# Reordering the set-up, the value products and the factor expansion of a retention stage

## The diff under test

On VectorE the masks of the queries and the slot destinations are computed ahead of the last two tiles' embedding sums instead of behind all of them, and the first pair's normed copies for the projections (`xn`) come ahead of those for the residual (`x`). On TensorE, in each period, the second value product of pair p - 1 goes behind the projections of queries and keys, where the first value product of pair p joins it; the second scores follow them and the variances follow the scores; the turning of the next normed rows goes ahead of the factor expansion. On ScalarE the queries' eviction goes ahead of the squares, and the keys' ahead of the deviations as before. On VectorE the reciprocal goes between the two halves of the second masking.

```diff
--- before.py
+++ after.py
@@ -615,15 +615,13 @@
             def stage2(p):
                 if live(p + 1):
                     turned(p + 1)
+                    queries(p + 1)
                 if live(p - 1):
                     squares(p - 1)
                 if live(p + 1):
-                    queries(p + 1)
+                    keys(p + 1)
                 if live(p - 1):
                     deviations(p - 1)
-                if live(p + 1):
-                    keys(p + 1)
-                if live(p - 1):
                     factors_turned(p - 1)
                 if live(p + 1):
                     gates(p + 1)
@@ -900,26 +898,26 @@
             def stage2(p):
                 if live(p):
                     scores(p, 0)
-                if live(p - 1):
-                    retain(p - 1, 1)
                 if live(p + 1):
                     queries(p + 1)
                     keys(p + 1)
                 if live(p - 1):
+                    retain(p - 1, 1)
+                if live(p):
+                    retain(p, 0)
+                    scores(p, 1)
+                if live(p - 1):
                     variances(p - 1)
-                if live(p):
-                    scores(p, 1)
-                    retain(p, 0)
                 if live(p + 1):
                     gates(p + 1)
                 if live(p - 1):
                     turn_factors(p - 1)
                 if live(p + 1):
                     values(p + 1)
+                if live(p + 2):
+                    turn_norm(p + 2)
                 if live(p - 1):
                     expand_factors(p - 1)
-                if live(p + 2):
-                    turn_norm(p + 2)
 
 
             def turn(dst, src, p):
@@ -1157,15 +1155,15 @@
                 dve.tensor_tensor(h[0:TP, t, :], bank[u][0:TP, 0:D], pos[:, :], ALU.add).then_inc(S["h_ready"], 1)
                 dve.wait_ge(S["h_ready"], t + 1)
                 dve.bn_stats(st[:, t, :], h[0:TP, t, :]).then_inc(S["h_stats"], 1)
-            pairs(dve, 0, NPAIR, embedded)
-
-
-            dve.wait_ge(S["norms_ready"], 1)
-            dve.wait_ge(S["weights"], 16 * (len(weights) + len(consts)))
-
             def normed(t):
+                x0_normed(t)
+                xn_normed(t)
+
+            def x0_normed(t):
                 dve.tensor_scalar(x[0:TP, t, 0:D], h[0:TP, t, :], rs[:, MEAN, t:t + 1], rs[:, RSTD, t:t + 1],
                                   ALU.subtract, ALU.mult).then_inc(S["x0_ready"], 1)
+
+            def xn_normed(t):
                 if t >= 2:
                     dve.wait_ge(S["xnT_done"], t // 2)
                 dve.tensor_scalar(xn[t % 2], h[0:TP, t, :], rs[:, MEAN, t:t + 1], rs[:, BOTH, t:t + 1],
@@ -1212,11 +1210,11 @@
                 dve.tensor_copy(bvc[:, 1, :], bvc[:, 0, :]).then_inc(S["prep"], 1)
                 dve.wait_ge(S["prep"], 6)
 
-            def decay_scores(p, u):
+            def decay_scores(p, u, groups=range(4)):
                 t = 2 * p + u
-                if p > 0:
+                if p > 0 and groups[0] == 0:
                     dve.wait_ge(S["av_done"], t - 1)
-                for r in range(4):
+                for r in groups:
                     dve.wait_ge(S["scores_done"], 4 * t + r + 1)
                     dve.tensor_tensor(ss[u][:, r, :, :], bank[r][0:TP, 0:4 * TP].rearrange("p (a b) -> p a b", a=4),
                                       decay[:, r, :, :], ALU.mult).then_inc(S["mask_done"], 1)
@@ -1241,12 +1239,14 @@
                 if live(p + 2):
                     normed(2 * p + 4)
                     normed(2 * p + 5)
-                if live(p - 1):
-                    factors_inverted(p - 1)
                 if p == -1:
                     centre_values()
                 if live(p):
-                    decay_scores(p, 1)
+                    decay_scores(p, 1, range(2))
+                if live(p - 1):
+                    factors_inverted(p - 1)
+                if live(p):
+                    decay_scores(p, 1, range(2, 4))
                 if live(p + 1):
                     values(p + 1)
                 if live(p - 1):
@@ -1433,9 +1433,18 @@
                 if has(s, -1):
                     choose_experts(s - 1)
                     choice_kept(s - 1)
+            pairs(dve, 0, NPAIR - 1, embedded)
+            dve.wait_ge(S["weights"], 16 * (len(weights) + len(consts)))
             mask_queries()
+            embedded(NT - 2, 0)
             destinations()
-            for p in range(-2, NPAIR - 1):
+            embedded(NT - 1, 1)
+            dve.wait_ge(S["norms_ready"], 1)
+            for t in range(2):
+                xn_normed(t)
+            for t in range(2):
+                x0_normed(t)
+            for p in range(-1, NPAIR - 1):
                 if 2 * p + 4 <= FIRST < 2 * p + 6:
                     dve.wait_ge(S["norms_ready"], 2)
                 stage2(p)
```

## The program it belongs to

```python
h = concat([cls, patches @ W + b], axis=1)          # (64, 37, 256)
z = layernorm(h); xn = _ln(z, norm1_w, norm1_b)
q, k, v = heads(xn @ wq + bq), heads(xn @ wk + bk), heads(xn @ wv + bv)
scores = einsum('bhnd,bhmd->bhnm', q, k) * hd ** -0.5
ret = einsum('bhnm,bhmd->bhnd', scores * Dmat, v)
gn = (ret - mean(ret)) / sqrt(var(ret) + EPS) * gn_w + gn_b   # per head
a = z + (silu(xn @ wg + bg) * gn) @ wo + bo
u, g = split(_ln(a, norm2_w, norm2_b) @ w_in + b_in, 2)
h = h + a + (silu(u) * g) @ w_out + b_out
x = layernorm(h)
h = h + silu(x @ sgT) * (x @ suT) @ sdT + routed_experts(x)   # top 4 of 8 groups, top 6 of 64
```

## Baseline

| | |
|---|---|
| median of three runs | 768.39 us |
| profiled execution, its own time | 768.0 us |
| its span | 766.1 us |
| TensorE (PE) busy | 731.9 us, 96% |
| weight loads (PEld) busy | 643.0 us, 84% |
| VectorE (DVE) busy | 419.3 us, 55% |
| ScalarE (ACT) busy | 345.1 us, 45% |
| GpSimd (POOL) busy | 349.7 us, 46% |
| mean granted TensorE clock | 0.982 |
| share of TensorE in the chain that ended last | 81% |

### One profiled run, no edit

How to read it: one execution, slowest core, us unless ns; L and a number is a source line. 1 busy time by engine, 2 the same in 40 slices (tenths; PEclk the granted TensorE clock), 3 DMA queues, 4 the chain that set the end, 5 groups by cost and what they waited for, 6 DMA issues and landing times.

```text
span 766.1 us, 16719 instructions
## 1 busy us (share of the span) xinstructions
PE 731.9 (96%) x5250; PEld 643.0 (84%) x5250; DVE 419.3 (55%) x1527; ACT 345.1 (45%) x862; POOL 349.7 (46%) x397
## 2 busy tenths in 40 slices
PE   5997999999979999999999999999999999999986
PEld 3885888888858888888887889999999999999764
DVE  0334566666554778877755545454444434444487
ACT  0001453535433554454443256666666666666200
POOL 1006521212000177777777536666666656666300
PEclk8999999999989999999988999999999999999999
DMA  5789923232200022222223376677785755564597
GB/s 180 227 278 261 273 78 99 83 96 87 71 1 1 0 89 90 89 89 95 92 101 107 119 227 187 187 228 207 215 267 173 211 158 164 171 175 119 211 418 288
DMA packets 78826, 119.00 MB, mean 155 GB/s; under 512 B 13708, under 2 KB 61845, under 8 KB 78742
## 3 DMA queue, kind: packets, MB, share of 16 engines
q1 hardware_dynamic: 33968, 58.17, 23.4%
q10 hardware_dynamic: 31046, 29.55, 14.0%
q0 software_dynamic: 13728, 30.24, 11.1%
HBM read 126.21 MB, written 54.92 MB: 236 GB/s over the span
## 4 chain that ended last, share of the span: by engine, by line
PE 81%; DVE 5%; DMA 5%; issue 4%; POOL 3%; ACT 1%; SPq 0%; ACTq 0%; DVEq 0%; POOLq 0%
PE bank L775 74%; PE bank L1088 4%; DMA W<-y_tok 3%; POOL y_tok L550 2%; PE bank L930 1%; DMA W<-in_b_tok 1%; PE bank L814 1%; DMA W<-in_cls 1%; DMA y_tok<-W 1%; DVE W L1559 1%; DVE W L1554 0%; DVE W L1552 0%; POOL x_slots L527 0%; DVE W L1556 0%; POOL W L516 0%
## 5 line engine op out<-in xcount | busy, mean ns | idle before, releaser
L775 PE MATMUL bank<-W 128*128 128x128 f32 (+9 forms) x4759 | 707.3, 324 | 21.5 <-DVE W L1157 4.6
L775 PEld LDWEIGHTS bank<-W 128*128 128x128 f32 (+5 forms) x4759 | 602.0, 176 | 104.6 <-issue 23.7
L550 POOL DMA_INDIRECT y_tok<-W x174 | 170.7, 981 | 110.2 <-issue 80.9
L527 POOL DMA_INDIRECT x_slots<-W x114 | 115.3, 1011 | 41.7 <-issue 31.3
L1508 DVE TENSOR_TENSOR W<-bank,W 128x128 f32<-128x128 f32 x174 | 50.7, 292 | 136.0 <-ACT W L738 135.6
L746 ACT ACTIVATE W<-bank,W 128x256 f32<-128x256 f32 x174 | 82.4, 474 | 90.5 <-PE bank L775 68.8
L1088 PE MATMUL bank<-W 128*128 128x128 f32 x348 | 66.7, 273 | 1.2 <-issue 1.2
L732 ACT ACTIVATE W<-bank 128x256 f32<-128x256 f32 x174 | 66.7, 384 | 0.6 <-PE bank L1088 0.6
L1221 DVE TENSOR_TENSOR W<-bank,W 111x444 f32<-111x444 f32 x88 | 48.3, 612 | 11.8 <-PE bank L775 11.8
L664 ACT ACTIVATE W<-bank,W 128x256 f32<-128x256 f32 (+3 forms) x60 | 27.4, 456 | 57.5 <-PE bank L775 56.6
L507 POOL TENSOR_TENSOR W<-W 111x256 f32<-111x256 f32 x22 | 15.8, 718 | 81.9 <-DVE W L1167 81.9
(11 more groups left out here) (155 smaller groups left out, 484.6 us busy)
## 6 DMA issues: line engine op xcount, KB each, us to landing
W<-in_moe SPq DMA_DIRECT2D x174, 384.0 KB
W<-x_slots ACTq DMA_DIRECT2D x166, 137.0 KB, 2.4
W<-y_tok SPq DMA_DIRECT2D x18, 768.0 KB, 10.6
x_slots<-W SPq DMA_DIRECT2D x1, 8768.0 KB, 33.5
W<-in_patches SPq DMA_DIRECT2D x20, 333.0 KB, 5.9
y_tok<-W POOLq DMA_INDIRECT x174
x_rows<-W SPq DMA_DIRECT2D x22, 111.0 KB
h_rows<-W SPq DMA_DIRECT2D x22, 111.0 KB
```

Source lines behind the costliest of these rows:

```text
L527: pool.indirect_dma_start(x_slots, bass.IndirectOffsetOnAxis(ap=slot_i[0:n, t, k:k + 1], axis=0), x[0:n, t, :], None, bounds_check=NE * CA ...
L550: pool.indirect_dma_start(y_tok, bass.IndirectOffsetOnAxis(ap=idx_y[:, b // 2 % EXTRA, b % 2:b % 2 + 1], axis=0), ys[b % YRING], None, bou ...
L775: return pe.matmul(out_, lhsT, rhs, start=start, stop=stop)
```

## On the chip

The edit saved 0.74% of the run time.

The changed kernel takes 764.88 us, the median of seven runs, against 769.84 us for the kernel before in the same rounds. The ratio is 0.9926 with a 95% interval of 0.9906 to 0.9946, so the gain is 0.74%, about 5.7 us of 769.84 (4.2 to 7.2); the two medians themselves differ by 4.96 us.

A forecast was written before the change was run, and what follows sets the result against it. The prediction took TensorE to set the pace in the retention stage and to bound the later stages too. From 768.4 us it took off 2.3, 0.4 and 1.0, giving 764.7 us, range 761.5 to 767.5.

The forecast's parts named there:

- The gap: Ahead of the first projection: masks and destinations moved into idle time, needed copies first, so the first transposition starts 2.3 us earlier.
- The clock: In the first projections: a shorter gap may let TensorE's clock stay up, returning 0.4 us of 1.2 us.
- The periods: In the retention stage: two adjoining value products save one change of shape, 0.1 us in each of ten periods, 1.0 us together.
- The feared wait: In each of ten periods: variances to turning come too late, TensorE waits some 0.7 us, giving 773 us; slower 0.09.

## Afterwards

### Why the forecast of 764.7 us held, and which of its terms did not

The forecast had three terms: 2.3 us from the gap ahead of the first projections, 0.4 us from TensorE's clock, and 1.0 us from the periods (0.1 us in each of ten). The total was near the measured median of 764.88 us and the direction right, but part of that is luck. The forecast started from 768.4 us, the median of three runs, and took off 3.7; in the rounds of the comparison the kernel before took 769.84 and the gain was 5.7 us (4.2 to 7.2). So the gain was forecast too small, and the lower starting point hid it. The third term was a third of what was measured and rested on the wrong pair of pieces.

**The main cause.** The gain has two parts. VectorE's reordered set-up is worth about half: with it alone the kernel took 766.32 us against 769.21 us, ratio 0.9964, because the normed rows that TensorE turns first come earlier. TensorE's shorter periods are the other half: each fell from 12.756 to 12.364 us, 3.14 us over eight. Of these 0.392 us, 0.346 come from one swap. The factor expansion works on 32 rows and stood between the value projection and the turning, which both use the full array; now it stands next to the first scores, which also work in strips of 32 rows. With this swap alone, on top of the set-up, the period was 12.410 us. With the old order kept and the expansion's operands widened to 128 rows by zeros it was 12.418. Changing the shape that TensorE works in, to 32-row strips and back, cost about 0.34 us in every period.

The Trainium skill, in "TensorEngine Tiling (Array Packing)", section Key Properties, says: "Changing tiling mode (not just tile) drains the TensorE". The trace agrees as far as it can show this: the stretch from the values' eviction to the first masking took 2.60 us with the pair of changes and 2.28 without it, and TensorE waits for no semaphore in either.

**The gap: a step was missed, and the size met by luck.** The forecast let the first transposition start 2.3 us earlier, and the projections with it. In the two profiles the transposition came 3.16 us earlier (75.29 to 72.13) and the projections 2.35 (76.95 to 74.60). But 0.48 us of both were there at the last embedding sum ahead of the changed code (65.97 before, 65.49 after). The change itself moved the transposition by 2.68 us and the projections by 1.87 only, as their wait for ScalarE's eviction grew from 1.06 to 1.86 us. All six profiles with the new set-up have the same 9.11 to 9.12 us from that sum to the projections, against 10.98 before. The chain of waits shows what stood in the way:

```profile
71.12 0.61 PE bank L801 x4
...
71.83 1.28 ACT L703
73.11 0.01 issue
73.12 0.59 ACT W L703
73.70 0.85 ACT W L572 x2
74.56 0.04 issue
74.60 8.20 PE bank L773 x32
```

ScalarE first loads its function table (1.28 us) and copies the expansion's selection matrix, and only then evicts the turned rows. Before, VectorE's late copies hid that. So the gain on VectorE was larger than forecast, a new limit on ScalarE took more than the surplus away, and the 2.35 us near the forecast 2.3 come from the earlier start of this one profile.

**The clock: not what happened.** The forecast counted 0.4 us for a clock that would stay up over a shorter gap. It did not: the granted clock was 0.65 in the first 4.9 us of the projections, against 0.72 in 5.0 us before. Before, it stood at 0.50 (1.2 GHz) in the first 2 us of the projections and was back at 1.00 (2.4 GHz) 3.2 us behind their start; after, it stood at 1.00 in the first 1 us, at 0.50 from 76.70 to 79.30, and at 0.99 behind that. So the slow part moved to later projections and did not go. The stretch from the first projection to the next transposition still shrank from 8.41 to 8.04 us, since an idle time of 0.40 us before the gates, a wait for ScalarE's eviction of the queries, is gone. The gain of that size came, but not from a clock that stayed up. In one of the six profiles with the new set-up the clock did stay at 1.00, after the same waits. There the stretch took 7.03 us although the wait was back (0.39 us), so the slower projections seem to have covered it elsewhere; in the other five it took 8.03 to 8.04.

**The periods: the step that failed.** The forecast credited the adjoining value products with "one change of shape" at an estimated 0.1 us in each of ten periods. It did not see that the expansion's place decides two more changes, and the 0.1 us came from no measurement. The swap of expansion and turning gave 0.346 us a period; all the rest of the reordering, the adjoining products included, added 0.046 (12.410 to 12.364). Parting the products again inside the changed order cost 0.136, so adjoining them did shorten the period, while the rest of the reordering made it longer by 0.09 (12.410 to 12.500). The saving applies to eight periods here, not ten: behind the last turned factors of the eight, the kernel with the swap alone took 18.86 us to the first MLP products, as the kernel before did. Why different changes of shape cost different amounts was not settled.

**The feared wait did not come.** The forecast let the squares come 3 us later and the square root 2.3 us later, and left roughly 0.7 us before the factors are turned; 0.75 us is there between the reciprocal and the turning in the trace after. The conclusion was right, the number in part by luck: the square root started 3.36 us ahead of the turning before, and 2.3 us later would leave 1.06 us for the square root (0.29) and the reciprocal (0.35), so some 0.4 us of margin. After, it started 1.42 us ahead, so 1.94 later. (On ScalarE the keys' eviction stood behind the square root before and stands ahead of it after.) That the margin is small shows when the variances are put ahead of the second scores, directly behind the value products: TensorE then waits 0.32 us for the squares and its weight load 0.19 us for the reciprocal in every period, and the period grows to 12.868 us.

### What to carry to other kernels

In a stage where TensorE never waits, list the shape of each piece in its stream (full array, strips of rows, strips of columns) and look for the changes around the loop: a piece on 32 rows between two full-array pieces cost 0.34 us a turn here, and either moving it next to another 32-row piece or widening it with zeros removed that. The number of changes tells where to look and not what they cost: two orders with eight changes each took 12.410 and 12.500 us. Before moving a producer to a later place, add up the chain that hangs on it; here 0.75 us of margin was left, and the variances one piece earlier already waited. When one engine's set-up is shortened, look for the engine whose own first work, such as a table load, was hidden behind it. And measure an earlier start from the last event that the change cannot touch: here 0.48 of the 2.59 us at the first turned factors were there before any changed instruction.

### What the runs showed of the hardware that was not expected

Widening the expansion from 32 to 128 rows made TensorE faster, 12.756 to 12.418 us a period, though it processes zeros: the number of rows was not what the pieces cost.

Changes of shape are not all alike: a pair of changes to 32-row strips and back took 0.346 us, while parting the value products, one change more by the count, cost 0.136, and going from that swap alone to the whole change, also one fewer by the count, gave 0.046.

The profile's matmul rows report TensorE as busy without a gap through these changes of shape. They are visible as a longer distance between the same two events on another engine (2.60 against 2.28 us), and in the weight-load rows, where the first load for the expansion waited 0.34 us for nothing that the profile names; with the expansion next to the scores, or widened to 128 rows, that wait is not shown.

The 64 instructions behind the last period took 4.73 us in two of the seven profiles and 6.28 to 6.32 in the other five, after the same wait of 1.09 us, at a granted clock of 0.92 and 0.85 in the stretch in the two profiles compared above. In the profile after, the clock stood at 1.00 in the first microsecond behind that wait and at 0.50 (1.2 GHz) from 209.20 to 212.20 us; before, it stood at 1.00 throughout these instructions.
